# A Perceiver block on one core: retention and feed-forward one tile further behind attention, and no products of a constant tile

## The chip, the core and the metric

The kernel runs on one core of one Trainium2 chip. The core has five engines, each with its own queue of instructions, which it works off in order: TensorE (PE; its weight loads are PEld in the profile), VectorE (DVE), ScalarE (ACT), GpSimd (POOL) and SyncE (SP), which here only starts DMA transfers. The engines wait for each other by semaphores. The metric is the device time of one launch in microseconds (us).

## The reference, cut to what matters

One block of a network over 32 sequences of 32 positions with 256 channels each (x), and for each sequence a context of 257 rows with 192 channels:

```python
# cross attention, 16 heads of 16, over LayerNorm(x) and the context
scores = einsum('bhid,bhjd->bhij', q, k) * scale; attn = softmax(where(mask, scores, -max))
x1 = x + (attn @ v) @ Wo
# retention: LayerNorm, RMS norm, q k v ff = x_ @ w_qkvff.T, xpos rotation, causal decay per head,
# group norm of the result, times a SiLU gate, projection, plus a gelu branch through w_ff
x2 = x1 + LayerNorm(x1) + ...
# feed-forward: gelu(LayerNorm(x2) @ W1t.T + b1) @ W2t.T + b2, W1t and W2t rounded to -1, 0, 1
out = x2 + ...
```

Every matrix product that matters is done in pairs or triples of 16-bit products (a high part and a low part), so one product of the reference is two or three on PE.

## The kernel before, in words

The 1024 rows are cut into T = 8 tiles of 128 rows, four sequences each. Attention of a tile goes through the four sequences b: `context_transposed`, `keys`, `values`, four `scores` (one for each group g of four heads), two `probs_transposed` and two `attend` (the product of probabilities and values). One sequence's stages pass from PE to ACT (high part, exponential), to DVE (low part, mask) and to POOL. The rest of a tile is some twenty stages with two-letter names, one behind the other: OT, WO (output projection), TR, QK, GA, VR, FFN (the products of retention), T2, ST, Y (the retention itself), ACCff, YT, ACC (its output), T3, Ha, Hb, O2 (feed-forward). Each name exists on every engine that has a part in it; POOL's parts are called `norm`, `nrm_`, `residual`, `qk_sum`, `v_blocks`, `r_queries`, `gates`, `y_rstd_`, `ffn_norm`, `out_bias`, `low_a`, `low_b`. Weights are transposed on PE in 14 jobs (`weights`) during tiles 0 and 1.

The order of the work is written out by hand, for each engine apart: `step(t)` lists the stages of a period with their tile (attention of tile t, and, for example, WO of tile t - 1 and Y of tile t - 2), and the table `moved` says which stages are taken out of that list and played right behind another one; `runner` (line 72) puts both together. Nothing else decides the order; whatever stands in a queue waits for what stands ahead of it. The last tile uses banks of PSUM of its own (`LAST`, line 285). `keep_busy` (line 429) multiplies a tile of ones into a bank nobody reads, 18 times ahead of the first work and 27 times in the tail. The attention output of a tile, `o_c`, is one buffer, written by POOL's `output_scaled` and read by OT.

## Time and profile before

| what | us |
|---|---|
| median of 3 runs | 378.57 |
| lowest, highest | 377.15, 381.22 |
| the profiled execution | 379.79 |
| its span, first to last instruction | 378.0 |

Busy time in the span: PE 340.6 us, DVE 293.4, ACT 248.8, POOL 240.9. The busy share of an engine in a stretch of the span is read from the windows view; what an instruction waited for stands in brackets in the timeline; the chain of waits is the sequence of work that ended last, followed back from the end. PE's instructions overlap: one lasts longer than the distance to the next, so the time that PE needs for many of them is their number by the distance of two starts, not by their length. The stretches below are cut where PE starts the first scores of a tile: tile 0 at 18.27 us, tile 1 at 66.25, tile 2 at 95.13, tile 3 at 132.80, tile 4 at 170.38, tile 5 at 207.96, tile 6 at 245.92, tile 7 at 285.18; the last `attend` ends at 328.20.

### The profile page before, as it was taken

What the parts mean: (1) busy time and instruction counts of PE and PEld (TensorE: products, weight loads), DVE (VectorE), ACT (ScalarE), POOL (GpSimd) and SP (SyncE); (2) the same over time, 40 slices, a digit from 0 to 9 for tenths busy, and PEclk for the clock granted to TensorE, in tenths of its full rate; (3) what the DMA queues carried; (4) which work ended last, traced back from release to release, by engine and by line L of the source; (5) the groups of instructions that cost most, each with busy time, mean ns of one, the idle gap of its engine ahead of it and who ended that gap; (6) DMA issues with size and microseconds to landing.
All of it is one profiled execution on the core that took longest, in us unless ns stands there. A gap on an engine that the chain in (4) does not pass through costs nothing.

```text
span 378.0 us, 11825 instructions
## 1 busy us (share of the span) xinstructions
PE 340.6 (90%) x4193; PEld 268.9 (71%) x4193; DVE 293.4 (78%) x859; ACT 248.8 (66%) x634; POOL 240.9 (64%) x394
## 2 busy tenths in 40 slices
PE   7777767999999999999999999999999999678774
PEld 3555556787788878787879787878887878456543
DVE  1535887889998799879987998799879978765543
ACT  2436965897895988598859885988587559314102
POOL 1632188446984888488848884888488767624450
PEclk9898958999999999999999999999999999998889
DMA  6299645111210301030103010311020000000000
GB/s 190 75 281 260 131 78 123 48 30 33 59 50 9 80 19 44 12 91 21 41 10 90 22 39 11 90 26 29 12 62 16 16 2 3 16 0 2 16 0 15
DMA packets 33337, 20.32 MB, mean 54 GB/s; under 512 B 12704, under 2 KB 32384, under 8 KB 33280
## 3 DMA queue, kind: packets, MB, share of 16 engines
q1 hardware_dynamic: 32832, 19.18, 19.4%
q8 instruction: 34, 0.56, 0.6%
q10 hardware_dynamic: 448, 0.39, 0.4%
q14 instruction: 23, 0.19, 0.2%
HBM read 18.47 MB, written 1.10 MB: 52 GB/s over the span
## 4 chain that ended last, share of the span: by engine, by line
PE 63%; issue 11%; DVE 10%; POOL 8%; ACT 6%; SPq 1%; DMA 1%; DVEq 0%; POOLq 0%; ACTq 0%
PE p_pt L500 6%; PE p_r L731 4%; PE p_s L485 3%; POOL w_t L1750 3%; PE p_r L580 2%; PE p_ct L445 2%; PE p_r L528 2%; PE p_kv L457 2%; PE p_kv L469 2%; PE p_r L549 2%; PE p_o L517 2%; PE p_r L742 2%; PE p_s L487 2%; PE p_s L486 2%; PE p_kv L473 2%
## 5 line engine op out<-in xcount | busy, mean ns | idle before, releaser
L983 ACT ACTIVATE prob_raw<-sm,neg_max 128x257 f32<-128x257 f32 x128 | 64.4, 505 | 4.1 <-DVE neg_max L1250 3.6
L1227 DVE SCALAR_TENSOR_TENSOR p_lo<-p_pt,p_hi 128x512 f16<-128x512 f32 x64 | 43.7, 683 | 15.2 <-ACT p_hi L949 14.8
L1250 DVE CUSTOM_DVE_ANT_0 sm<-p_s,mask_b 128x257 f32<-128x257 f32 x128 | 50.8, 420 | 4.6 <-PE p_s L487 3.7
L949 ACT ACTIVATE p_hi<-p_pt 128x512 f16<-128x512 f32 x64 | 38.1, 596 | 15.2 <-PE p_pt L500 14.6
L500 PE MATMUL p_pt<-ident,prob_raw 128*128 128x128 f32 x256 | 41.2, 284 | 4.8 <-DVE p_lo L1227 3.8
L500 PEld LDWEIGHTS p_pt<-ident,prob_raw 128*128 128x128 f32 x256 | 29.0, 144 | 11.7 <-issue 8.2
L1684 POOL TENSOR_TENSOR c<-ctx_s,c 128x384 f16<-128x384 f32 x32 | 31.2, 976 | 6.0 <-ACT c L949 5.9
L1272 DVE COPY o_raw<-p_o 32x64 f32<-32x64 f32 x128 | 27.8, 217 | 7.0 <-PE p_o L519 4.0
L517 PE MATMUL p_o<-v_s,p_hi 128*128 128x64 f16 x256 | 29.3, 195 | 3.5 <-DVE p_lo L1227 1.8
L949 ACT ACTIVATE v_s<-p_kv 128x512 f16<-128x512 f32 x32 | 19.2, 601 | 19.9 <-PE p_kv L473 19.8
L518 PE MATMUL p_o<-v_s,p_hi 128*128 128x64 f16 x256 | 29.2, 194 | 0.0
L519 PE MATMUL p_o<-v_s,p_lo 128*128 128x64 f16 x256 | 29.2, 194 | 0.0
L517 PEld LDWEIGHTS p_o<-v_s,p_hi 128*128 128x128 f16 x256 | 23.9, 99 | 5.9 <-issue 5.7
L949 ACT ACTIVATE c_t<-p_ct 128x768 f16<-128x768 f16 x32 | 26.0, 813 | 0.5 <-PE p_ct L445 0.5
L1227 DVE SCALAR_TENSOR_TENSOR k_lo<-p_kv,k_hi 128x512 f16<-128x512 f32 x32 | 22.0, 688 | 5.5 <-ACT k_hi L949 5.5
L983 ACT ACTIVATION_READ_ACCUMULATOR prob_raw<-sm,neg_max 128x1 f32 x128 | 24.7, 193 | 0.0
L1227 DVE SCALAR_TENSOR_TENSOR v_s<-p_kv,v_s 128x512 f16<-128x512 f32 x32 | 21.9, 686 | 3.5 <-ACT v_s L949 3.3
L485 PE MATMUL p_s<-k_hi,qbd_hi 64*128 64x257 f16 x128 | 20.5, 284 | 4.1 <-POOL qbd_lo L1730 1.5
L518 PEld LDWEIGHTS p_o<-v_s,p_hi 128*128 128x128 f16 x256 | 23.4, 99 | 0.7
L1813 POOL TENSOR_TENSOR y_rstd<-y_ve,halves 128x16 f32<-128x16 f32 x8 | 23.3, 2915 | 0.7
L519 PEld LDWEIGHTS p_o<-v_s,p_lo 128*128 128x128 f16 x256 | 23.4, 99 | 0.0
L1702 POOL TENSOR_TENSOR last_pv<-vl,prob_raw 128x64 f32<-128x64 f32 x32 | 9.8, 305 | 19.9 <-ACT prob_raw L983 19.8
(309 smaller groups left out, 1216.5 us busy)
## 6 DMA issues: line engine op xcount, KB each, us to landing
ctx_s<-in_ctx SPq DMA_DIRECT2D x32, 192.0 KB, 3.2
mask_b<-mask_dram SPq DMA_DIRECT2D x32, 64.2 KB, 3.1
w_n<-in_w SPq DMA_DIRECT2D x2, 1024.0 KB, 12.5
qkvff_n<-in_qkvff SPq DMA_DIRECT2D x1, 1280.0 KB, 7.5
xq<-in_x SPq DMA_DIRECT2D x8, 128.0 KB, 3.1
xr<-in_x SPq DMA_DIRECT2D x8, 128.0 KB, 2.9
out<-qkvff_n SPq DMA_DIRECT2D x8, 128.0 KB, 2.3
vl<-vl_dram SPq DMA_DIRECT2D x4, 224.0 KB, 5.5
```

Source lines behind the costliest of these rows:

```text
L485: mm(o, qbd_hi[rows, m, b, :, :], k_hi[rows, par, m, :], start=True, stop=False)
L500: last = nc.tensor.transpose(p_pt[:, at:at + P], prob[:, par, 2 * pair + i, P * j:P * j + P], ident[:, :])
L517: mm(o, p_hi[:, pair, 2 * i + j, :], v_s[:, b, j, g, 0, :], start=(j == 0), stop=False)
L518: mm(o, p_hi[:, pair, 2 * i + j, :], v_s[:, b, j, g, 1, :], start=False, stop=False)
L519: last = mm(o, p_lo[:, pair, 2 * i + j, :], v_s[:, b, j, g, 0, :], start=False, stop=(j == 1))
L949: return nc.scalar.activation(o, i, ACT.Copy, scale=scale)
L983: nc.scalar.activation(prob[:, par, g, :], sm[:, g, :], ACT.Exp, bias=neg_max[:, g:g + 1], scale=-1.0, accum_out=sums[:, b, g:g + 1]).then ...
L1227: return v.scalar_tensor_tensor(out=o, in0=x, scalar=scale, in1=high, op0=ALU.mult, op1=ALU.subtract)
L1250: v.tensor_tensor_reduce(sm[:, g, :], p_s[half][:, 0:M], mask_b[:, b, :], -(HD ** -0.5), HUGE, ALU.add, ALU.min, neg_max[:, g:g + 1]).then ...
L1272: v.tensor_copy(o_raw[rows, par, :, :], own).then_inc(sem("o_taken"), 1)
L1684: g_.tensor_tensor(c_16[:, par, :, CC:], ctx_s[:, b, :, :], c_16[:, par, :, 0:CC], ALU.subtract).then_inc(sem("lo_done"), 1)
L1813: g_.tensor_tensor(y_rstd[:, :], y_ve[:, :], halves[:, 0, :], ALU.pow).then_inc(sem("y_rstd_ready"), 1)
```

## The change

Retention and feed-forward stages stand one tile further behind attention: WO of tile t - 2 (it was t - 1) in the period of tile t, Y of t - 3 (it was t - 2), and so on. Since OT now comes later, `o_c` is a ring of three outputs, which lie in `qkvff_n`, free by then. All `moved` tables are new, and so is the order of the loads on SP, which are functions in a table of their own now. The products of the constant tile are gone. In the last tile the spread of the queries (`last_r_queries`) is done by four copies on ACT instead of two products on DVE, and the sum of the rotated halves is taken on DVE instead of POOL.

```diff
@@ run_steps, tiles
-        filler = sb("filler", [P, 512], F16)
-        o_c = sb("o_c", [P, TB, 64])
+        o_c = qkvff_n[:, 3:6, :].rearrange("p i (b n) -> p i b n", b=TB)
@@ SP: the order of the loads (each is a function)
+                (load_context, 0, 0): [(load_mask_bytes,), (load_ident,)],
+                (load_context, 0, 1): [(load_masks,), (load_wq,), (load_xq, 0), (load_last,),
+                                       (load_value_weights,), (load_context, 0, 2), (store_mask,),
+                                       (load_qkvff,), (load_vectors,), (load_mask, 0, 0),
+                                       (store_last_values,), (load_mask, 0, 1), (load_ffn,), (load_gated,)],
+                (load_mask, 0, 2): [(load_first_values,)],
...
+                (load_context, 2, 3): [(load_wo,)],
+                (load_mask, 7, 2): [(store, 3), (load_mask, 7, 3)],
+                (load_xr, 5): [(load_mask, 7, 1)],
@@ PE
-            def keep_busy(o, n):
-                for _ in range(n):
-                    mm(o[:, :], filler[:, 0:P], filler[:, :], start=True, stop=True)
...
-                last = heads_transposed(bank(u, "OT"), [o_c[:, b, :] for b in range(TB)])
+                last = heads_transposed(bank(u, "OT"), [o_c[:, u % 3, b, :] for b in range(TB)])
...
-            keep_busy(p_o, 18)
@@ PE, moved, the last rows
-                (scores, 7, 3, 3): [(attend, 7, 2, 0), (Y, 6)],
-                (OT, 7): [(YT, 6)],
-                (TR, 7): [(T3, 6), (Ha, 6)],
-                (T2, 7): [(VR, 7)],
-                (Y, 7): [(FFN, 7), (ACCff, 7)],
+                (TR, 6): [(attend, 7, 3, 0), (attend, 7, 3, 1), (QK, 6)],
+                (GA, 6): [(OT, 7), (T3, 5), (WO, 7), (VR, 6)],
+                (FFN, 6): [(Ha, 5), (Hb, 5)],
+                (T2, 6): [(O2, 5), (TR, 7)],
+                (ST, 6): [(GA, 7)],
+                (Y, 6): [(QK, 7)],
+                (T2, 7): [(FFN, 7), (YT, 6)],
+                (ST, 7): [(ACC, 6)],
+                (Y, 7): [(T3, 6), (Ha, 6), (Hb, 6), (YT, 7)],
+                (ACC, 7): [(O2, 6), (T3, 7), (Ha, 7), (Hb, 7), (O2, 7)],
@@ PE, step
-                run(ST, t - 2)
+                run(ST, t - 3)
-                run(WO, t - 1)
+                run(WO, t - 2)
@@ ACT
+            def last_r_queries():
+                act.wait_ge(sem("qk_t_ready"), T)
+                act.wait_ge(sem("st_done"), T - 1)
+                act.wait_ge(sem("masks_in"), 32)
+                for a in range(A):
+                    last = copy(rbd[:, :, :, a, :], qk_t[:, 0:2, :].rearrange("p m (b r) -> p m b r", b=TB),
+                                head_mask[:, a:a + 1])
+                last.then_inc(sem("rbd_ready"), 1)
@@ DVE, QK
+                if u + 1 == T:
+                    dve.wait_ge(sem("qk_taken"), 3 * T)
+                    dve.wait_ge(sem("t2_done"), u)
+                    v.tensor_tensor(qk[:, :, :].rearrange("p k n -> p (k n)"), qk_cos[:, :], qk_sin[:, :], ALU.add
+                                    ).then_inc(sem("qk_ready"), 1)
@@ POOL, output_scaled
-                need(pool, sem("ot_done"), t)
-                g_.tensor_tensor(o_c[:, b - 1:b + 1, :].rearrange("p b (g n) -> p (b g) n", g=G),
+                need(pool, sem("ot_done"), t - 2)
+                if t == 0:
+                    pool.wait_ge(sem("job_done"), 6)
+                g_.tensor_tensor(o_c[:, t % 3, b - 1:b + 1, :].rearrange("p b (g n) -> p (b g) n", g=G),
@@ POOL, moved, tile 0
-                (last_key, 0, 2): [(last_value, 0, 0), (rms_scaled,)],
-                (queries, 0, 3): [(wo_scaled,)],
-                (last_key, 0, 3): [(q_norm, 1)],
+                (queries, 0, 0): [(rms_scaled,)],
+                (queries, 0, 1): [(last_key, 0, 2), (half_weights,), (last_key, 0, 3), (q_norm, 1)],
+                (last_key, 1, 2): [(wo_scaled,)],
```

Three places show how the instructions moved. POOL in tile 0, before, from the values of the context's last row to tile 1's norm (wo is the output projection, q_ve and q_rstd the norm of x):

```order
L1702 TENSOR_TENSOR last_pv<-vl,prob_raw 128x64
L1843 TENSOR_SCALAR rms_up<-rms 128x2
L1730 TENSOR_TENSOR qbd_hi<-q_hi,head_mask 128x2x128
L1730 TENSOR_TENSOR qbd_lo<-q_lo,head_mask 128x2x128
L1847 TENSOR_SCALAR wo<-wo 128x512
L1692 COPY k_hi<-kl_hi 128x2
L1693 COPY k_lo<-kl_lo 128x2
L1676 TENSOR_SCALAR q_ve<-q_mv 128x1
L1678 TENSOR_TENSOR q_rstd<-q_ve,halves 128x1
```

and now:

```order
L2005 TENSOR_SCALAR gn_w<-gn_w 128x2
L2006 TENSOR_SCALAR gn_b<-gn_b 128x2
L1856 COPY k_hi<-kl_hi 128x2
L1857 COPY k_lo<-kl_lo 128x2
L1840 TENSOR_SCALAR q_ve<-q_mv 128x1
L1842 TENSOR_TENSOR q_rstd<-q_ve,halves 128x1
L1896 TENSOR_TENSOR qbd_hi<-q_hi,head_mask 128x2x128
L1896 TENSOR_TENSOR qbd_lo<-q_lo,head_mask 128x2x128
L1866 TENSOR_TENSOR last_pv<-vl,prob_raw 128x64
```

The scaling of wo is gone from here (it stands in tile 1), the norm of tile 1's x is two sequences earlier, and the scaled group-norm weights gn_w, gn_b stand ahead of it. SP's queue at the start, before (mask_b is one sequence's mask, spread over all partitions; qkvff_n the large weight matrix):

```order
L355 DMA mask_dram<-mask_all 32x257
L333 DMA mask_b<-mask_dram 128x257 x4
L362 DMA vl_dram<-v_last 32x256
L367 DMA vl<-vl_dram 32x4x64 x4
L338 DMA xq<-in_x 128x256
L373 DMA rms<-in_rms 128x2x1
L374 DMA qkvff_n<-in_qkvff 128x10x256
```

and now:

```order
L371 DMA mask_dram<-mask_all 32x257
L391 DMA rms<-in_rms 128x2x1
L392 DMA qkvff_n<-in_qkvff 128x10x256
L427 DMA b_gate<-in_b_gate 64x1x1 x4
L427 DMA gn_w<-in_gn_w 64x1x1 x4
L427 DMA gn_b<-in_gn_b 64x1x1 x4
L334 DMA mask_b<-mask_dram 128x257
L375 DMA vl_dram<-v_last 32x256
```

The large weights and twelve small vectors went ahead of the first mask. ACT behind the last exponential of the program, before (x_hi is TR's part, w_n the gelu of Ha and Hb, ff_g that of FFN, squares the first step of the RMS norm):

```order
L949 ACTIVATE p_hi<-p_pt 128x512
L1032 ACTIVATE squares,sum_sq<-xn 128x256
L949 ACTIVATE f_hi<-p_r 128x256
L949 ACTIVATE x_hi<-p_ct 128x512
L1019 ACT_TABLE_LOAD
L1019 ACTIVATE w_n<-p_r,b 128x128 x8
L949 ACTIVATE vr<-p_s 128x256
L1043 ACTIVATE gate_th<-gate_b 128x256
```

and now:

```order
L1023 ACTIVATE p_hi<-p_pt 128x512
L1023 ACTIVATE x_hi<-p_r 128x512
L1023 ACTIVATE f_hi<-p_r 128x256
L1119 ACTIVATE gate_th<-gate_b 128x256
L1023 ACTIVATE vr<-p_r 128x256
L1130 ACT_TABLE_LOAD
L1130 ACTIVATE ff_g<-p_r 128x512
L1095 ACTIVATE w_n<-p_r,b 128x128 x4
L1108 ACTIVATE squares,sum_sq<-xn 128x256
```

Before, the tail began with tile 7's squares; now stages of tiles 6 and 5 (x_hi to w_n) stand ahead of them.

## Rows read from the trace of the kernel before

**Rows 1.** Windows, all engines: stretch in us, busy us (instructions), granted clock, DMA.
```profile
0.00:18.27 18.27, 13.57 (x65) 7.86 (x65) 5.92 (x15) 6.71 (x11) 7.72 (x18) 0.91 0.49 135
18.27:66.25 47.98, 35.72 (x311) 26.73 (x311) 32.48 (x88) 30.15 (x77) 23.41 (x37) 0.82 0.71 173
66.25:95.13 28.88, 28.20 (x344) 22.86 (x343) 25.85 (x84) 24.18 (x65) 15.51 (x32) 1.00 0.14 37
...
170.38:207.96 37.58, 37.41 (x510) 30.94 (x509) 33.21 (x103) 29.35 (x77) 28.91 (x49) 1.00 0.15 41
...
285.18:328.20 43.02, 40.01 (x590) 31.70 (x588) 36.55 (x113) 28.90 (x74) 30.66 (x44) 1.00 0.04 11
328.20:378.00 49.80, 34.63 (x325) 23.75 (x321) 24.61 (x51) 9.20 (x26) 18.32 (x22) 0.89 0.02 6
```

**Rows 2.** Timeline, PE: start us, length, line, tiles, shape, count.
```profile
200.08 0.27 PE L458 MATMUL p_kv<-c_t,wkv_lo 128*128 128x256 f16 x1
200.19 0.27 PE L459 MATMUL p_kv<-c_t,wkv_hi 128*128 128x256 f16 x1
...
202.17 0.22 PE L678 MATMUL p_r<-x_hi,qkvff_hi 128*128 128x128 f16 x1
202.23 0.22 PE L679 MATMUL p_r<-x_hi,qkvff_lo 128*128 128x128 f16 x1
```

**Rows 3.** Chain of waits, 170 to 208 us: start, length, engine, tile, line.
```profile
177.99 0.62 PE p_r L706 x32
...
180.61 0.58 PE p_r L717 x32
...
198.38 0.22 PE p_r L625
...
199.03 0.44 PE p_pt L500 x4
201.23 0.22 PE p_r L558 x2
```

**Rows 4.** Chain of waits, 0 to 80 us: one weight job on PE.
```profile
67.31 0.45 PE p_r L788 x8
```

**Rows 5.** Timeline, PE, start of the program: the constant tile's products.
```profile
1.44 5.96 PE L433 MATMUL p_o<-filler 128*128 128x512 f16 x18 [1.44 <-DVE filler L1546]
```

**Rows 6.** Timeline, POOL, tile 0: in brackets idle us, ended by whom.
```profile
36.93 1.52 POOL L1847 TENSOR_SCALAR wo<-wo 128x512 f32<-128x512 f32 x1 [5.47 <-DMA wo<-in_wo]
...
46.81 0.22 POOL L1676 TENSOR_SCALAR q_ve<-q_mv 128x1 f32<-128x1 f32 x1 [7.99 <-DVE q_mv L1279]
```

**Rows 7.** Timeline, SP's queue, start of the program: DMA issues.
```profile
11.34 1.76 SPq L333 DMA_DIRECT2D mask_b<-mask_dram  x4
...
18.92 0.47 SPq L374 DMA_DIRECT2D qkvff_n<-in_qkvff  x1
```

**Rows 8.** Lines of POOL after the last attention product: busy us, mean ns.
```profile
L1813 POOL TENSOR_TENSOR y_rstd<-y_ve,halves 128x16 f32<-128x16 f32 x2 | 5.8, 2916 | 0.2
L1750 POOL TENSOR_TENSOR w_t<-w_n,w_t 128x512 f16<-128x512 f32 x2 | 2.5, 1280 | 0.0
L1786 POOL TENSOR_TENSOR w_n<-vr,batch_mask 128x1024 f32<-128x1024 f32 x1 | 2.3, 2343 | 0.0
```

**Rows 9.** Timeline, DVE, tail.
```profile
348.19 3.86 DVE L1452 TENSOR_TENSOR w_n<-scratch,head_mask 128x512 f32<-128x512 f32 x2
```

**Rows 10.** Timeline, ACT, tail.
```profile
348.12 0.38 ACT L949 ACTIVATE vr<-p_s 128x256 f32<-128x256 f32 x1 [1.51 <-PE p_s L627]
```

**Rows 11.** Chain of waits, tail.
```profile
346.78 0.67 PE p_kv L692 x4
...
356.04 0.42 ACT y_sq L1060
...
368.31 0.45 PE p_s L558 x2
...
375.45 0.42 DVE qkvff_n L1385
```

More of the change, by code:

```diff
@@ L89, in run_steps @@
 def run_steps(engine, step):
-    for t in range(T + 3):
+    for t in range(T + 4):
         step(t)
@@ new lines, in _ @@
+            run = runner(moved, [])
+            def step(t):
+                run(load_mask, t, 0)
+                run(load_context, t + 1, 0)
+                run(load_mask, t, 1)
+                run(load_context, t + 1, 1)
+                run(load_mask, t, 2)
+                run(load_xq, t + 2)
+                run(load_context, t + 1, 3)
+                run(load_xr, t - 2)
+                run(load_context, t + 1, 2)
+                run(load_mask, t, 3)
+            for t in range(-2, T + 2):
+                step(t)
@@ new lines, in _ @@
+                (scores, 2, 3, 1): [(GA, 0)],
+                (attend, 2, 1, 1): [(FFN, 0)],
+                (probs_transposed, 2, 2, 1): [(T2, 0)],
+                (keys, 3, 1): [(ST, 0)],
+                (context_transposed, 4, 0): [(YT, 0), (attend, 3, 0, 1), (keys, 3, 3)],
+                (scores, 3, 2, 3): [(context_transposed, 4, 1)],
+                (FFN, 1): [(T3, 0)],
+                (probs_transposed, 3, 2, 1): [(Ha, 0)],
+                (values, 4, 0): [(Hb, 0)],
+                (keys, 4, 1): [(O2, 0)],
@@ L1017, in hidden @@
                 act.wait_ge(sem("h_done"), 2 * u + 1 + first // 4)
+                if u == 0 and first == 0:
+                    act.wait_ge(sem("tab_in"), 16 * 6)
                 for m in range(4):
@@ L1214, in step @@
+                run(probs_high, t, 2, 1)
+                run(values_high, t + 1, 0)
+                run(exps, t, 3, 2)
                 run(probs_high, t, 3, 0)
                 run(exps, t, 3, 3)
-            for t in range(-1, T + 2):
+                run(keys_high, t + 1, 1)
+                run(context_taken, t + 1, 2)
+            for t in range(-1, T + 3):
                 step(t)
@@ L1907, in _ @@
+                run(output_scaled, t, 1)
+                run(last_key, t + 1, 0)
+                run(last_value, t, 2)
+                run(context_low, t + 1, 3)
+            for t in range(-2, T + 3):
                 step(t)
```

917 lines of the change are left out of this document (516 added, 401 removed).

## The prediction

> **What bounds the kernel now.** I read the windows first, then PE's timeline, the chains of waits, and last the queues of POOL, SP, DVE and ACT at the two ends of the program.
>
> In the windows [rows 1] the period of tile 4 shows PE busy 37.41 of 37.58 us, at full clock, DVE 33.21, ACT 29.35, POOL 28.91. Tiles 2 to 6 all take 37.6 to 39.3 us between their first scores, so PE sets the pace there: a period is as long as the PE work in it. Tile 1 is shorter (28.88) because retention and feed-forward have not begun; PE is busy 28.20 of it, but DVE 25.85 and ACT 24.18, not far behind. Tile 0's stretch is different: 47.98 us, no engine above 35.72, DMA at 0.71, granted clock 0.82. The tail of 49.80 us is the chain of tile 7's own retention and feed-forward, each engine busy for a part of it (DVE 24.61, ACT 9.20, POOL 18.32 and PE 34.63, of which 27 products of the constant tile are work nobody needs). Tile 7's stretch has 40.01 of 43.02.
>
> PE's price list: two products of 256 columns start 0.11 us apart, of 128 columns 0.06 [rows 2] (0.056 in longer series); from the chain, ST is 0.62, Y 0.58, one product of 512 columns 0.22, four transposes 0.44, T3 0.22 [rows 3], and a weight job of eight transposes 0.45 [rows 4]. The numbers of products per stage are the code's.
>
> I take the span apart at the same cuts: the start (18.27), tile 0's stretch (47.98), from tile 1's first scores to the last product of attention (328.20 - 66.25 = 261.95), the tail (49.80).
>
> **Middle, 261.95 us.** One tile further behind attention means that a tile's worth of stages slides off the right end of this stretch, into the tail. In the new table these stand behind the last attend and stood ahead of it before: QK of tile 6 (6 x 0.22 = 1.3), GA (12 x 0.056 = 0.7), VR (6 x 0.11 = 0.7), FFN (24 x 0.056 = 1.3), T2 (four products, like four transposes) 0.44, ST 0.62, Y 0.58, and of tile 5 T3 0.22, Ha and Hb (32 x 0.056 = 1.8), O2 (16 x 0.11 = 1.8): together 9.4 us. Three weight jobs (3 x 0.45 = 1.35) go from tile 1's stretch to tile 0's, and half a us of attention comes the other way. PE's work here falls by 10.2 us, and as PE is the bound, so should the time: **-10**.
>
> Nothing else may take PE's place for that. By the same prices PE's work in tile 1's stretch goes from 29.2 to 26.5, in tile 2's from 37.9 to 28.5, in tile 3's from 38.4 to 36.6, in tile 4's to 35.8, and in tile 7's from 39.1 to 46.1. So tiles 1 and 2 lose 12 us and tile 7 gets 7 more. Tile 2's stretch becomes what tile 1's is now: attention with next to nothing beside it, which passed in 28.88 us with ACT at 24.18 and DVE at 25.85 [rows 1]. That is why I expect it at about 29.5, and the gain whole. If tiles 1 and 2 fell by only half, since ACT and DVE with their order inside a sequence have no more than 3 us to give, the term is -4. If tile 7's stretch also filled its 3 us without PE work (43.02 - 40.01), it is -13.
>
> The ring of three outputs lets `output_scaled` of a tile wait for OT of three tiles before; the one buffer waited for OT of the tile before. With OT two periods behind, three buffers keep that wait as slack as it is: nothing. The stores of output follow the new order on SP, some behind a mask's load; a load for a tile two ahead has a period of slack: nothing, with a few us if one comes late.
>
> **Tile 0's stretch, 47.98 us.** Its PE work is 27 us at full clock; the rest is waiting. The row of wo shows POOL standing 5.47 us for the weights' transfer before it may scale them, and 7.99 us later for the norm of tile 1's x, with all of POOL's queue behind it [rows 6]. In the change wo is loaded later and scaled in tile 1's period, the norm comes two sequences earlier, and what DVE makes of it starts earlier. Not all of 5.47 + 7.99 = 13.5 us is on the path, as DVE (32.48 busy) and ACT (30.15) have to work in this stretch too. Back to back at DVE's 32.48 with gaps of two us is a floor of about 34: -14. Against it stands SP: a DMA issue takes 1.76 / 4 = 0.44 us [rows 7], the first mask was issued at 11.34 us; now it has the vectors and qkvff_n, which was issued at 18.92, ahead of it. Some seven or eight more issues are 3.3 us, so 14.5 us or so, and its bytes queue behind the 1.3 MB of qkvff_n at the stretch's 173 GB/s (7.6 us). First scores need no mask; the first exponential does. If that lands 4 us late and nothing else is gained, +4. I take **-5**, about the one wait removed outright, 5.47, nearer to what the rows show than either end.
>
> **Start, 18.27 us.** Without the 18 products (5.96 us, from 1.44 on [rows 5]) nothing is taken off the path: PE waits for data anyway. They kept PE active ahead of the first real work. The stretch's granted clock is 0.91 [rows 1], so 18.27 x 0.09 / 0.5 = 3.3 us of it at the lower level (1.2 GHz) and the rest at 2.4. PE's other work in it is 13.57 - 5.96 = 7.6 us. Some of that, up to 5 us, may take twice as long now; most of it waits for transfers. **+1**, between 0 and +5.
>
> The Trainium skill, page "TensorE: Matmul & The Clock Gate", section "What's actually happening", holds that the throttled clock is the default and activity is what releases it, so that a PE which stops computing falls to half rate. That speaks against this part of the change. By that rule the start would get the +5 and the tail more, the third rival below; by the rows alone, where the clock fell in the tail (0.89) in spite of 27 such products, the effect is small.
>
> **Tail, 49.80 us.** Taken away: the query spread on DVE, 3.86 us [rows 9], becomes four copies on ACT; one of 128 x 256 takes 0.38 [rows 10], so 4 x 0.38 = 1.5, a gain of 2.3; the sum on DVE instead of POOL saves about 0.7 by my estimate. The 27 products (27 x 0.22 = 5.8 of PE) stood in waits, so their leaving gives PE room, not time. Added: 9.4 us of PE work and its followers. PE had 34.63 - 5.8 = 28.8 of 49.80, it has about 38 after: still room. POOL is the engine to watch, since its order is fixed: ahead of tile 7's pieces now stand tile 6's group norm (2.9), its spread of v (2.3) and the low parts of tile 5 (2.5) [rows 8]. POOL's load goes from 18.3 to some 30 of 50. On tile 7's path I count one spread of v (2.3), the low parts (2.5) and half of O2 of tile 5 (0.9), 5.7 in all, against 3.0 saved: **+3**. Bounds: -3 (all added work hidden), +15 and more (rival four).
>
> **Sum.** 378.0 + 1 - 5 - 10 + 3 = 367.0 us of span. The profiled execution is 379.79, 1.8 above its span, so 368.8; and it lies 1.2 above the median of 378.57. **Predicted: 367.5 us**, 2.9% faster. Less than 1% is about what a measurement cannot tell here, as three runs spread from 377.15 to 381.22.
>
> **Rivals.**
> 1. *Early tiles bound by others.* Tiles 1 and 2 do not shrink with their PE work: the middle gives -4 or -5 instead of -10, time 372.5 to 373. For it: in tile 1's stretch DVE is at 25.85 and ACT at 24.18 of 28.88. Against: PE at 28.20 of 28.88 there leaves them no wait of their own to show.
> 2. *Tile 0 opens up.* POOL's two waits were both on the path; 48 us become 36 to 40, a term of about -11, time 361. For it: the sum of 13.5 us in [rows 6]. Against: DMA at 0.71 and the masks behind qkvff_n.
> 3. *The clock.* Without the constant tile PE works at 1.2 GHz through the start (+5, not +1), and a further 11 us of the tail, as long as it has now (49.80 x 0.11 / 0.5), go to the lower level; with PE busy 0.7 of the time that stretches about 4.5 us of work. 367.5 + 4 + 4.5 = 376. For it: each fall of the clock before came after PE had idled. Against: the middle, at 1.00, does not need the products.
> 4. *Slower: the tail in series.* Behind the last attend three tiles are open. Each queue is worked in its written order; if tile 6's retention and tile 5's feed-forward do not lie in tile 7's waits but ahead of it, the tail grows by them. Their lengths by tile 7's own: T2 to y_sq, 346.78 to 356.04, 9.3 us, and T3 to the last sum, 368.31 to 375.87, 7.6 us [rows 11]: +16.9 on top of +3. 367.5 + 16.9 = 384.4. It decides (slower by over 1%, 382.4) once the tail is 17.9 us longer, beyond 67.7 us. For it: POOL and ACT have stages of tile 6 ahead of tile 7's squares. Against: the sequences of attention in the last period give tile 6's early stages time, and PE has 12 us of room.
> 5. *The change does nothing.* Were the period set by the chain through an engine other than PE, moving work back would leave the middle as it is; 37.41 busy of 37.58 excludes this nearly.
>
> **How the numbers follow.** The forecast's own case (363 to 372) has 0.45; rival 1 0.20; rival 2 0.17; rival 3 0.10; rival 4 0.07; rival 5, with 378, 0.01. The range reaches from rival 2 to rival 3: 360 to 377. Faster by over 1% (below 374.8): the first three and little of rival 3, less their upper ends, 0.80. Within 1%: most of rival 3, the upper end of rival 1, rival 5, and a milder tail in series, 0.11. Slower: rival 4 and late stores or masks with it, 0.09.
>
> **What the new profile would show.** Right: from tile 1's first scores to the last attend 252 us; the stretches of tiles 1 and 2 both below 30 us with PE above 26 busy; a period of tiles 3 to 5 as long as its PE work; tile 0's stretch 43 us, POOL without a wait on wo; the tail 53 us, four copies of 0.4 us where 3.86 stood. Wrong for the middle: tile 2's stretch above 33 us with PE idle against ACT or DVE. Wrong for tile 0: DVE or ACT waiting for DMA of mask_b after 18 us. The clock: a mean below 0.8 in the start or the tail. The tail in series: tile 7's T2 more than 30 us behind the last attend, where it stood 18.6 behind (346.78 - 328.20), ended by POOL or ACT with stages of tile 6 ahead.

## The result

Over 20 runs each the changed kernel takes 374.5 us (median; 371.65 to 377.84) and the kernel before 379.25 (376.25 to 382.65). The ratio is 0.987, with a 95% interval of 0.984 to 0.990: 1.3% faster, where 2.9% was forecast. The time lies in the forecast range (360 to 377), the size does not hold: 367.5 was 7 us too low.

The profiled execution has a span of 374.7 us, 3.3 less than before. The medians differ by 4.8: this execution, at 376.54 us, is 2 us above its median, and its tail is the longest seen of this kernel (below, with `e13_a_same`). The view of windows of the changed kernel, cut at the same events as before (columns: stretch; its length; busy us of PE, PEld, DVE, ACT, POOL with their instructions; granted clock; DMA share; GB/s); the first row is the start, then the stretches of tiles 0, 1, 2, 3, 4 and 7, and the tail:

```profile
0.00:22.83 22.83, 10.50 (x51) 7.62 (x52) 5.61 (x14) 7.13 (x12) 7.61 (x21) 1.00 0.61 169
22.83:63.49 40.66, 31.75 (x320) 23.74 (x321) 31.94 (x88) 30.46 (x76) 20.59 (x36) 0.92 0.53 148
63.49:89.78 26.29, 26.01 (x324) 21.15 (x323) 23.79 (x78) 23.04 (x62) 14.98 (x35) 1.00 0.50 97
89.78:118.54 28.76, 28.43 (x347) 22.95 (x347) 25.67 (x83) 25.36 (x66) 18.30 (x34) 1.00 0.16 43
118.54:156.46 37.92, 36.95 (x493) 29.69 (x492) 32.78 (x100) 28.96 (x76) 27.05 (x48) 1.00 0.14 37
156.46:192.22 35.76, 35.76 (x468) 28.63 (x467) 30.87 (x99) 26.30 (x68) 26.48 (x45) 1.00 0.16 43
...
268.59:319.10 50.51, 47.73 (x666) 37.80 (x664) 42.11 (x129) 32.55 (x83) 33.88 (x51) 1.00 0.06 18
319.10:374.75 55.65, 41.35 (x468) 31.66 (x464) 30.39 (x69) 15.37 (x43) 28.33 (x33) 0.85 0.03 8
```

Against [rows 1], by the four terms of the forecast:

| term | before | after | difference | forecast |
|---|---|---|---|---|
| start, to the first scores | 18.3 | 22.8 | +4.6 | +1 |
| tile 0's stretch | 48.0 | 40.7 | -7.3 | -5 |
| middle, tile 1's first scores to the last attend | 261.8 | 255.6 | -6.2 | -10 |
| tail | 50.0 | 55.7 | +5.7 | +3 |
| span | 378.0 | 374.7 | -3.3 | -11 |

(Here and below the cut between middle and tail is the start of the last product of attention, some 0.1 us from the prediction's.)

**Start.** PE's timeline of the changed kernel (start us, length, line, tiles, shape, count; in brackets idle us and what ended it):

```profile
8.60 0.28 PE L837 MATMUL p_r<-ident,last_n 32*128 32x32 f32 x1 [8.60 <-DMA last_n<-in_ctx]
...
19.57 0.42 PE L497 MATMUL p_kv<-c_t,wkv_hi 128*128 128x256 f16 x1
19.78 0.42 PE L498 MATMUL p_kv<-c_t,wkv_lo 128*128 128x256 f16 x1
...
20.87 0.27 PE L499 MATMUL p_kv<-c_t,wkv_hi 128*128 128x256 f16 x1
20.98 0.27 PE L500 MATMUL p_kv<-c_t,wkv_lo 128*128 128x256 f16 x1
```

Products of 256 columns start 0.21 us apart at 19.6 and 0.11 apart, as in [rows 2], from 20.8 on: what PE did before that ran at the lower level, 1.2 GHz. The granted clock of that window is printed as 1.00 all the same; the record begins with the first change, at 20.7 us, so for a start the spacing of products must be read, not the clock column. In the kernel before, after the 18 products of [rows 5], the same products were 0.11 apart already at 15.5. That is as the Trainium skill has it, "TensorE: Matmul & The Clock Gate", section "What's actually happening": throttled by default, released by activity.

**Middle.** Two things lengthen it. The first is in the products of `scores`. Each group of four heads takes three products, which use 64 of PE's 128 rows. Where the scores of two groups on different halves stand directly behind each other, their products start in pairs and six pass in the time of three. PE's timeline of the changed kernel, tile 3:

```profile
118.54 0.29 PE L525 MATMUL p_s<-k_hi,qbd_hi 64*128 64x257 f16 x2
118.66 0.28 PE L526 MATMUL p_s<-k_lo,qbd_hi 64*128 64x257 f16 x2
118.77 0.28 PE L527 MATMUL p_s<-k_hi,qbd_lo 64*128 64x257 f16 x2
118.98 0.28 PE L497 MATMUL p_kv<-c_t,wkv_hi 128*128 128x256 f16 x1
...
128.14 0.28 PE L525 MATMUL p_s<-k_hi,qbd_hi 64*128 64x257 f16 x1
...
128.57 0.70 PE L587 MATMUL p_r<-wo,o_t 128*128 128x256 f32 x2
```

Two groups took 0.44 us (118.54 to 118.98), one group by itself 0.43 (128.14 to 128.57), because WO stands between it and its partner. The old `step` on PE keeps the sixteen groups of a tile in eight pairs; the new one (counting sequence and group) parts (1, 2) from (1, 3), which pairs with (2, 0) now, and leaves (2, 3), (3, 0) and (3, 1) alone between other stages. In tiles 1 to 7, 4 of 112 groups stood alone before, all in tile 7, and 24 do now. PE's busy time on these products alone (length of the stretch, PE busy, clock), before, in tile 3's stretch and in the whole middle:

```profile
132.80:170.38 37.58, 4.10 (x49) 1.00 0.15 41
66.25:328.04 261.79, 29.66 (x336) 1.00 0.13 35
```

and now:

```profile
118.54:156.46 37.92, 5.42 (x48) 1.00 0.14 37
63.49:319.08 255.59, 34.91 (x336) 1.00 0.16 39
```

The second is waits. Waits of PE in tile 3's stretch, and in tile 7's (who waited for whom: us in total, times, longest), both of the changed kernel:

```profile
PE p_r L661 <- DVE f_lo L1423: 1.0, 1, 1.0
```

```profile
PE p_r L773 <- DVE y_t L1548: 1.0, 1, 1.0
PE p_r L748 <- DVE st L1509: 0.5, 1, 0.5
PE p_r L587 <- DVE o_t L1409: 0.5, 1, 0.5
PE p_r L653 <- DVE x L1556: 0.3, 2, 0.2
```

Stages of retention between the last sequences of attention (ACC, Y, WO) wait for DVE, whose queue holds attention's own work too. But PE waited before the change as well: all waits of 0.2 us or more that this view lists for the middle are 4.2 us before and 5.0 now, in tile 7 2.8 (with one of 0.2 on POOL) and 2.7.

### The profile page after: what moved, and what is told of

Its sections match the earlier page's. It is cut to its first block, busy times and chain, and to the rows that moved or that the text cites. A ratio compares the mean times of both kernels' runs of the same rounds, so it can differ in the third digit from the quotient of the medians.

```text
span 374.7 us, 11736 instructions
## 1 busy us (share of the span) xinstructions
PE 334.0 (89%) x4148; PEld 265.1 (71%) x4148; DVE 288.8 (77%) x857; ACT 248.1 (66%) x636; POOL 235.3 (63%) x393
## 4 chain that ended last, share of the span: by engine, by line
PE 65%; DVE 8%; POOL 8%; issue 6%; ACT 2%; DVEq 0%; POOLq 0%; ACTq 0%
PE p_pt L540 7%; PE p_s L525 4%; PE p_r L762 2%; PE p_ct L485 2%; PE p_o L557 2%; PE p_r L568 2%; PE p_kv L509 2%; PE p_s L527 2%; PE p_s L526 2%; PE p_r L698 2%; PE p_kv L497 2%; PE p_o L559 2%; PE p_r L699 2%; PE p_o L558 2%; PE p_r L618 2%
## 5 line engine op out<-in xcount | busy, mean ns | idle before, releaser
L1359 DVE CUSTOM_DVE_ANT_0 sm<-p_s,mask_b 128x257 f32<-128x257 f32 x128 | 51.8, 419 | 10.2 <-PE p_s L527 8.2
L540 PE MATMUL p_pt<-ident,prob_raw 128*128 128x128 f32 x256 | 40.0, 279 | 2.4 <-DVE p_lo L1336 1.9
L1848 POOL TENSOR_TENSOR c<-ctx_s,c 128x384 f16<-128x384 f32 x32 | 29.5, 922 | 17.4 <-ACT c L1023 17.3
L540 PEld LDWEIGHTS p_pt<-ident,prob_raw 128*128 128x128 f32 x256 | 27.9, 141 | 6.2 <-issue 4.1
L525 PE MATMUL p_s<-k_hi,qbd_hi 64*128 64x257 f16 x128 | 23.3, 284 | 5.1 <-POOL qbd_lo L1896 4.0
L1023 ACT ACTIVATE k_hi<-p_kv 128x512 f16<-128x512 f32 x32 | 19.1, 598 | 8.9 <-PE p_kv L501 8.7
```

What stands on the lines that cost most here:

```text
L525: mm(o, qbd_hi[rows, m, b, :, :], k_hi[rows, par, m, :], start=True, stop=False)
L540: last = nc.tensor.transpose(p_pt[:, at:at + P], prob[:, par, 2 * pair + i, P * j:P * j + P], ident[:, :])
L1023: return nc.scalar.activation(o, i, ACT.Copy, scale=scale)
L1359: v.tensor_tensor_reduce(sm[:, g, :], p_s[half][:, 0:M], mask_b[:, b, :], -(HD ** -0.5), HUGE, ALU.add, ALU.min, neg_max[:, g:g + 1]).then ...
L1848: g_.tensor_tensor(c_16[:, par, :, CC:], ctx_s[:, b, :, :], c_16[:, par, :, 0:CC], ALU.subtract).then_inc(sem("lo_done"), 1)
```

## The experiments

All ratios are to the kernel before, run on the same chip, with 95% intervals. "After" is the changed kernel, 0.987 over 20 runs.

### The constant tile's products, one end at a time

Put back at the start of the changed kernel (`e1_a_start`; the tile of ones and the helper are left out here, as in the diffs below):

```diff
+            pe.wait_ge(sem("filler_ready"), 1)
+            keep_busy(p_o, 18)
             last_transposed()
```

> The changed kernel with the 18 products of a constant tile put back ahead of its first work (tail without them). Theory 'cold start': in the changed kernel PE's products of 256 columns start 0.21 us apart until 20.6 us and 0.11 apart after that, where before they were 0.11 apart from 15.5 on, so the first scores came at 22.83 instead of 18.27 us. With the 18 products the first scores should come at 19.5 to 20, and the run should take about 3 us less than the changed kernel (ratio to before about 0.979). Rival 'late loads': the first scores are late because last_n's load and the masks stand further back on SP (PE's first product at 8.60 instead of 7.33); then the first scores stay at 22 to 23 and the time at 0.987. Third possibility: scores earlier, but tile 0's stretch grows by as much, since it waits for transfers; time 0.987.

Ratio 0.983 (0.979 to 0.987), 373.26 us, not clear of the 0.987 without them. First scores at 22.26 instead of 22.83: the loads' rival was right on that, and the forecast -3 did not come. PE's timeline shows why the products were of little use:

```profile
1.44 6.63 PE L478 MATMUL p_o<-filler 128*128 128x512 f16 x18 [1.44 <-DVE filler L1660]
...
9.96 0.48 PE L850 MATMUL p_r<-last_t,prob_raw 128*128 128x32 f32 x2 [1.68 <-DVE last_t L1640]
```

PE then stood for last_t, and the full clock that they had brought was lost as the real work began. The window from 10.1 to 20.3 us has a granted clock of 0.50, half rate:

```profile
10.10:20.30 10.20, 9.21 (x42) 6.53 (x43) 2.86 (x7) 3.00 (x7) 2.70 (x7) 0.50 0.54 144
```

Put into the waits of the tail (`e2_a_tail`), 38 products into banks that nobody reads at that time:

```diff
-                (T2, 6): [(O2, 5), (TR, 7)],
-                (ST, 6): [(GA, 7)],
+                (T2, 6): [(fill_a,), (O2, 5), (TR, 7)],
+                (ST, 6): [(fill_b,), (GA, 7)],
-                (T2, 7): [(FFN, 7), (YT, 6)],
+                (T2, 7): [(FFN, 7), (fill_c,), (YT, 6)],
-                (Y, 7): [(T3, 6), (Ha, 6), (Hb, 6), (YT, 7)],
-                (ACC, 7): [(O2, 6), (T3, 7), (Ha, 7), (Hb, 7), (O2, 7)],
+                (Y, 7): [(fill_d,), (T3, 6), (fill_e,), (Ha, 6), (Hb, 6), (YT, 7)],
+                (ACC, 7): [(O2, 6), (fill_g,), (T3, 7), (Ha, 7), (Hb, 7), (O2, 7)],
```

> The changed kernel with 38 products of a constant tile put in PE's waits of the tail, none at the start. Theory 'clock in the tail': the granted clock of the tail (0.85 in 55.5 us, before 0.89 in 49.8) comes back to 0.9 or more and the tail gets 2 to 3 us shorter, ratio about 0.981. Rival 'order': the tail is 5.7 us longer because tile 6's and tile 5's stages are worked ahead of tile 7's; the clock makes no difference, tail 55 to 56 us, ratio 0.987 or, where the products get in the way, up to 0.992.

0.985 (0.982 to 0.989), 374.01 us, all six runs between 373.4 and 374.6. The window of its tail:

```profile
319.76:372.71 52.95, 43.00 (x507) 29.98 (x503) 30.78 (x69) 15.18 (x43) 28.54 (x33) 1.00 0.03 9
```

52.95 us at full clock, 2.7 less than the 55.65 at 0.85. In the medians this does not show: 0.985 is not clear of 0.987.

The same from the other side, the kernel before without its 18 products at the start (`e3_b_nostart`) and without its 27 in the tail (`e4_b_notail`), each the calls of `keep_busy` left out:

> The kernel before without the 18 products at the start, all else as it was. Theory 'cold start': products at half rate up to about 16 us or later, first scores at 20.5 to 21.5 instead of 18.27, time 0 to 3 us longer (1.000 to 1.008), less than that if tile 0's stretch absorbs it. Rival 'late loads': first scores at 18.3, ratio 1.000.

1.001 (0.998 to 1.005). First scores at 19.84, 1.6 us later, and products of 256 columns 0.11 apart from 17.3 us on, not from 15.5; the time did not show it beyond the noise.

> The kernel before without the 27 products in the tail. Theory 'clock in the tail': granted clock of the tail down from 0.89 to about 0.8, the tail 2 to 4 us longer, 1.005 to 1.01. Rival: they changed nothing, 1.000, or they stood in the way, 0.998.

1.015 (1.011 to 1.020): more than either theory gave. The window of its tail, against 49.80 us at 0.89 in [rows 1] (50.0 from the start of the last product):

```profile
328.85:383.45 54.60, 33.93 (x303) 25.06 (x299) 24.58 (x51) 9.31 (x26) 18.55 (x22) 0.75 0.02 6
```

So the products that "nobody needs" were worth 4.6 us of the tail before the change (54.6 against 50.0), and 6.0 us in the medians. That the change could drop them cheaply because 9.4 us of real work went into the same tail is likely, but no run shows it by itself.

Was the profiled tail of 55.65 us typical? The changed kernel once more, unaltered (`e13_a_same`):

> The changed kernel once more, unaltered, on the same chip as the next three, so that they can be compared with it directly and not over the kernel before only. All theories: ratio 0.984 to 0.990; first scores at 22.8; the tail without a constant tile 52.7 to 55.7 us, depending on how much of it falls on the lower clock level (6.8 to 17.1 us in the profiles so far).

0.991 (0.987 to 0.995), 375.13 us. The tail of this execution:

```profile
319.84:372.60 52.76, 37.69 (x469) 28.73 (x465) 30.86 (x69) 15.26 (x43) 28.31 (x33) 0.94 0.03 9
```

The same instructions in 52.7 us (the window ends 0.05 us behind the last one) at a clock of 0.94. The tail has several lengths by how much of it falls to the lower level. The profiles of all runs here that leave the tail as it is: 52.7 to 52.9 us at 0.94 in seven of them, 53.7 at 0.90, 54.5 at 0.87, 55.6 and 55.7 at 0.85. With the 38 products it is 53.0 in all four, so at 1.00 it is no shorter than at 0.94, and the first profile caught the longest form.

### Does PE set the pace of the middle?

Ten more products of 512 columns in each period of tiles 1 to 6 (`e5_a_pad`), and in tile 7's alone (`e17_a_pad7`, with `t == 7`):

```diff
             def keys(t, b):
+                if b == 2 and 1 <= t <= 6:
+                    keep_busy(p_kv, 10)
```

> The changed kernel with 10 more products of a constant tile (10 x 0.216 = 2.2 us of PE work) in each of the periods of tiles 1 to 6, ahead of the keys of the third sequence. It measures whether PE's work sets the length of each stretch of the middle. Theory 'PE binds everywhere in the middle': each of the six stretches grows by 2.2 us, tiles 1 and 2 too, 13 us in all (ratio 0.987 + 0.034 = 1.02). Rival 'others bind the early tiles': tiles 1 and 2 (26.3 and 28.8 us) and tile 3 (37.9 for a nominal 2 us less work) take part of the 2.2 us in waits that are there, and grow by under 1.2 us each, while tiles 4 to 6 grow by 2.2.

1.025 (1.018 to 1.031). Windows of the stretches of tiles 1 to 3:

```profile
66.35:94.80 28.45, 28.16 (x333) 22.13 (x333) 23.77 (x78) 23.03 (x62) 14.16 (x33) 1.00 0.48 90
94.80:125.71 30.91, 30.58 (x358) 23.95 (x357) 25.64 (x83) 25.35 (x66) 18.30 (x34) 1.00 0.15 40
125.71:165.43 39.72, 38.75 (x504) 30.50 (x503) 32.53 (x100) 28.98 (x76) 27.21 (x48) 1.00 0.14 36
```

26.29, 28.76 and 37.92 grew by 2.16, 2.15 and 1.80 for 2.16 us of products; tiles 4 to 6 by 2.14, 2.25 and 1.98. The early tiles are bound by PE as well; only tile 3's wait took in 0.4 us of the added work.

> The changed kernel with 10 more products of a constant tile (2.16 us of PE) in tile 7's period alone, ahead of the keys of its third sequence. In the run with such products in tiles 1 to 6 those stretches grew by 2.15 us each (tile 3 by 1.8); tile 7 was left out. Theory 'PE binds there too and the waits come on top of it': tile 7's stretch grows from 50.5 by 2.1 us. Rival 'in the last period the order of DVE's queue binds in places': it grows by 0 to 1.2 us, since PE has 4 us of waits in the last two sequences which take the products in.

0.994 (0.990 to 0.998). Tile 7's stretch:

```profile
267.97:320.58 52.61, 49.71 (x676) 38.83 (x674) 42.09 (x129) 32.58 (x83) 33.88 (x51) 1.00 0.07 17
```

50.5 became 52.6, +2.1. PE's waits in tile 7 are not slack that takes work in: they stand behind PE's own earlier work, through DVE, and move with it.

Two attempts to take such a wait away, each one stage of DVE moved. In tile 3 (`e9_a_t3`):

```diff
-                (mask_scores, 3, 3, 1): [(T3, 0)],
+                (mask_scores, 3, 3, 0): [(T3, 0)],
```

> The changed kernel with one stage of DVE moved: in tile 3's period the low part of tile 0's feed-forward input (T3 of tile 0) goes ahead of the mask of one more score. In the changed kernel PE stood 1.14 us there at QK/VR of tile 1, ended by DVE's f_lo; the stretch took 37.92 us where PE has 2 us less to do than before. Theory 'a wait of the new order ate it': the stretch of tile 3 falls to about 36.9, all others stay, time 1 us less (0.984). Rival 'the wait only moves to the next thing in DVE's queue': 37.5 to 37.9, ratio 0.987.

Tile 3's stretch fell from 37.92 to 37.58, tile 4's stayed at 35.8, the wait for f_lo from 1.0 to 0.6 us; the time, 0.991 (0.988 to 0.995), shows nothing. In tile 7 (`e16_a_yt`):

```diff
-                (norm, 6): [(YT, 5)],
+                (y_norm, 5): [(YT, 5)],
```

> The changed kernel with one stage of DVE moved in tile 7's period: the gate times the normed output of tile 5 (YT) goes ahead of the norm of tile 6, for which PE stood 1.2 us before its last product of retention there. Theory 'the middle lost time to waits inside the last sequence of attention': tile 7's stretch from 50.5 to 49.5, time 1 us less. Rival 'as in tile 3, where moving a stage gave 0.35 of 1.14 us: the wait turns up at the next stage': 50.0 to 50.5.

Neither theory: tile 7's stretch grew, from 50.5 to 51.4. Waits of PE there:

```profile
PE p_r L773 <- DVE y_t L1548: 1.0, 1, 1.0
PE p_r L653 <- DVE x L1556: 0.8, 2, 0.7
```

The wait for y_t stayed at 1.0, and the one for x grew from 0.3 to 0.8. Ratio 0.989 (0.984 to 0.994). Neither trial puts a pair of scores together again; no run here does.

### What opened tile 0, and what closed the start

The kernel before with wo loaded and scaled late (`e8_b_wo`), the one step on which the forecast's -5 rested:

```diff
-                (queries, 0, 3): [(wo_scaled,)],
+                (last_key, 1, 2): [(wo_scaled,)],
```

> The kernel before with one part of the change alone: wo loaded behind all other weights and scaled in tile 1's period (POOL's L1847, which waited 5.47 us for wo with POOL's queue behind it). Theory of the prediction 'the wait on wo was on the path': tile 0's stretch falls from 48.0 to about 43 us, time about 5 us less (0.987). Rival 'it was covered': POOL waits 8 us for DVE's q_mv right behind it anyway, tile 0's stretch stays at 47 to 48 us, ratio 1.000, and the gain of 7.3 us there has come from the order of the other stages.

1.001 (0.997 to 1.005), so a gain of 5 us is excluded: the rival. POOL's timeline has in the place of [rows 6]:

```profile
44.82 0.22 POOL L1676 TENSOR_SCALAR q_ve<-q_mv 128x1 f32<-128x1 f32 x1 [13.70 <-DVE q_mv L1279]
```

5.47 + 7.99 of idle became 13.70: the whole wait was for DVE, and the transfer hid in it. (Start and tile 0 together took 63.6 us in this profile, against 66.3, with tile 0's stretch at a clock of 0.89 and not 0.82. Such sums differ by 2 to 3 us between executions, below, and the ratio shows no gain.) In the changed kernel DVE's q_mv itself comes earlier:

```profile
36.76 0.22 POOL L1840 TENSOR_SCALAR q_ve<-q_mv 128x1 f32<-128x1 f32 x1 [1.31 <-DVE q_mv L1388]
```

The changed kernel with the large weights loaded late again (`e10_a_qkvff`):

```diff
-                                       (load_qkvff,), (load_vectors,), (load_mask, 0, 0),
-                                       (store_last_values,), (load_mask, 0, 1), (load_ffn,), (load_gated,)],
+                                       (load_vectors,), (load_mask, 0, 0),
+                                       (store_last_values,), (load_mask, 0, 1), (load_qkvff,), (load_ffn,), (load_gated,)],
```

> The changed kernel with the large weights qkvff_n loaded behind the twelve vectors and the first two masks again, as late as before (issue at about 18 us instead of 8.9). Theory 'the early load lets the weight jobs fill tile 0's waits': PE meets its first weight job at 21 us with nothing loaded and stands for the transfer (about 7.7 us from issue), first scores 4 us or more later or tile 0's stretch 4 us longer: start plus tile 0 at 67 to 70 us instead of 63.5, ratio 1.0. Rival 'the early load is worth nothing and delays the masks': start plus tile 0 at 62.5 to 63.5, ratio 0.985.

0.9995 (0.995 to 1.004): the whole gain of the change gone. First scores at 25.11, tile 0's stretch 42.07, together 67.2 against 63.5 (64.3 in the profile of `e13_a_same`). PE's wait at its first weight job:

```profile
PE p_r L791 <- DMA qkvff_n<-in_qkvff: 3.0, 1, 3.0
```

The early load of qkvff_n, which the forecast counted as a danger to the masks, is what the new order of the weight jobs stands on.

Then the start itself. last_n and x loaded earlier (`e6_a_last`), with that the queries' product ahead of the second context transposition (`e7_a_order`), both with the 18 products:

```diff
-                (load_context, 0, 0): [(load_mask_bytes,), (load_ident,)],
-                (load_context, 0, 1): [(load_masks,), (load_wq,), (load_xq, 0), (load_last,),
+                (load_context, 0, 0): [(load_ident,), (load_last,), (load_mask_bytes,)],
+                (load_context, 0, 1): [(load_xq, 0), (load_masks,), (load_wq,),
@@ e7_a_order alone: PE, ACT
-                (context_transposed, 0, 1): [(Q, 0)],
+                (XT, 0): [(context_transposed, 0, 0)],
+                (Q, 0): [(context_transposed, 0, 1)],
-                (context_taken, 0, 0): [(last_key_high,), (XT, 0)],
+                (context_high, 0, 1): [(last_key_high,), (XT, 0)],
```

> The changed kernel with the 18 products at the start and with last_n's and the first x's loads put forward on SP (last_n directly behind the identity). In the run with the 18 products alone PE reached full clock at 6.7 us, waited from 8.1 to 9.96, and fell back to half rate from 10.1 to 20.3, with the first scores at 22.26. Theory 'the products help only if the real work follows on them': last_n's products start at 7.3 us or before, the full clock holds to 12 us or more, first scores at 19 to 20, time 2 to 3 us below the changed kernel (0.98). Rival 'order on PE and ACT': the first scores hang on queries' product behind the second context transposition; they come at 21 to 21.5 and the time is 0.984.

> As the one with the loads put forward, and the queries' product ahead of the second context transposition on PE, x's transposed copy ahead of the context's on ACT, as before the change. Theory 'loads and warm clock': this adds 0.5 us at most. Rival 'order': first scores at 18.5 to 19 only here, 1 to 2 us earlier than with the loads alone. In both, what the time gains is what the first scores gain, unless tile 0's stretch (40.7 us) is held by transfers and grows instead.

0.984 (0.980 to 0.988) and 0.980 (0.975 to 0.986); first scores at 22.49 and 20.97. In the first, last_n's products came at 6.9 us, but the next ones waited for wv:

```profile
10.40 0.38 PE L850 MATMUL p_r<-last_t,prob_raw 128*128 128x32 f32 x2 [3.22 <-DMA prob_raw<-in_wv]
```

With wv first and last_t's copies still behind x's norm on DVE, everything else added (`e12_a_best`: also the products in the tail and tile 3's stage):

> Everything that helped, put on the changed kernel: the weights of the last rows, last_n and x loaded first on SP (before the change wk/wv had landed at 6.9 us, now at 9.8), queries' product ahead of the second context transposition, 18 products of a constant tile at the start and 38 in the tail, and the moved stage of DVE in tile 3. Theory 'start = wv load + order + cold PE': first scores at 18.0 to 18.7 instead of 22.8, tile 0's stretch 41, tail 53: about 368 us, ratio 0.972. Rival 'the earlier start is taken back by tile 0's stretch, which waits for qkvff_n and the masks': that stretch 44 to 45, time 371.5 to 372, ratio 0.98.

0.987 (0.983 to 0.990), first scores at 22.19: both theories missed the queue that held it. Its PE waits 4.29 us on DVE:

```profile
11.97 0.38 PE L849 MATMUL p_r<-last_t,prob_raw 128*128 128x32 f32 x2 [4.29 <-DVE last_t L1658]
```

DVE's x norm needs POOL, POOL stood for mask_u, whose load now came last. With last_t's copies put ahead of x's norm on DVE (`e14_a_early`, with the order of `e7_a_order` and the 18 products; `e15_a_early_tail` has the 38 in the tail too):

```diff
-                (load_context, 0, 0): [(load_mask_bytes,), (load_ident,)],
-                (load_context, 0, 1): [(load_masks,), (load_wq,), (load_xq, 0), (load_last,),
-                                       (load_value_weights,), (load_context, 0, 2), (store_mask,),
+                (load_context, 0, 0): [(load_ident,), (load_value_weights,), (load_last,), (load_xq, 0), (load_mask_bytes,)],
+                (load_context, 0, 1): [(load_wq,), (load_masks,), (load_context, 0, 2), (store_mask,),
@@ DVE
-                (q_norm, 0): [(last_taken,), (last_values,), (wkv_low,), (last_key_low,)],
+                (q_stats_, 0): [(last_taken,)],
+                (q_norm, 0): [(last_values,), (wkv_low,), (last_key_low,)],
```

> The changed kernel with the start as before the change: loads of wv, last_n, x first on SP; on DVE the copies of last_t ahead of x's norm (in the last trial they stood behind it, which waits on POOL and so on mask_u's load: PE stood 4.29 us for them); the queries' product ahead of the second context transposition; 18 products of a constant tile at the start. qkvff_n stays early. Theory 'the start is lost in this chain of loads and queues': first scores at 18 to 19 us, 4 us less than the changed kernel, time 3.5 to 4 us less. Rival 'qkvff_n's 1.3 MB keeps tile 0 waiting whatever the first scores do': tile 0's stretch grows from 40.7 to 44, time unchanged within 1 us.

0.986 (0.980 to 0.991), 374.58 us. The first two windows:

```profile
0.00:16.91 16.91, 13.52 (x69) 7.22 (x69) 6.04 (x15) 7.01 (x11) 6.90 (x20) 1.00 0.70 189
16.91:64.08 47.17, 34.76 (x321) 25.37 (x321) 32.02 (x88) 31.03 (x76) 21.08 (x37) 0.86 0.51 141
```

First scores at 16.9, earlier than in any other kernel here, and tile 0's stretch longer by as much: 64.1 together, as in the changed kernel (63.5 and 64.3 in two profiles). In this execution the earlier start bought nothing, with more of tile 0's stretch at the lower level (0.86 against 0.92).

> The same with 38 products of a constant tile in the tail. Theory 'clock in the tail': against the one without them 0.5 to 2 us less in the median, and a narrower spread of the runs, as the tail no longer takes one of several lengths; the tail 52.9 us with under 1 us at the lower level. Rival: the tail at full clock is no shorter (52.9 against 52.7 at 6.8 us of the lower level), median equal.

0.981 (0.977 to 0.986), 371.97 us. Its profile has 18.22 + 42.61 = 60.8 us up to tile 1, with the same instructions in the same order as the last one's 64.1: this part differs by 3 us between executions, here with tile 0's stretch at 0.92. Its tail is 53.0. So what an earlier start is worth hangs on the execution: nothing in one, 3 us in the other.

### The spread of the queries, and the best version

The changed kernel with the last spread on DVE (`e11_a_rbd`), the function of the kernel before in the place of the four copies on ACT:

> The changed kernel with the last spread of the queries on DVE again (two products of 3.86 us together) instead of four copies on ACT (1.5 us by the prediction's estimate). Theory: tail longer by 2.3 us, ratio 0.993. Rival 'it is covered': ST of tile 7 waits for other things as long, tail 55.7 as in the changed kernel; or longer than 2.3 (3 to 4 us) since tile 6's group norm stands behind it on DVE.

0.995 (0.991 to 0.998), 376.8 us, a tail of 53.97 against the 52.7 of `e13_a_same` at the same clock, 0.94: 1.3 us. ACT's and DVE's timelines of the changed kernel:

```profile
343.71 1.70 ACT L1023 ACTIVATE w_n<-scratch,head_mask 128x256 f32<-128x256 f32 x4 [1.24 <-DVE scratch L1466]
```

```profile
343.59 2.08 DVE L1533 TENSOR_TENSOR y_n<-y_ctr,y_rstd 128x256 f32<-128x256 f32 x1
```

POOL's beside it, and DVE's of this experiment:

```profile
343.50 1.89 POOL L1954 TENSOR_TENSOR w_n<-vr,batch_mask 128x1024 f32<-128x1024 f32 x1
```

```profile
343.23 2.83 DVE L1569 TENSOR_TENSOR w_n<-scratch,head_mask 128x512 f32<-128x512 f32 x2
345.98 0.41 DVE L1532 TENSOR_TENSOR y_n<-y_ctr,y_rstd 128x256 f32<-128x256 f32 x1
```

The four copies are 1.70 us as costed (1.5), but DVE's y_n, which is next on the path, took 2.08 us in place of 0.41. And the spread on DVE takes 2.83 us here, not the 3.86 of [rows 9].

The start of `e7_a_order` with the 38 products in the tail (`e18_a_order_tail`):

> The changed kernel with last_n and x loaded earlier, the queries' product ahead of the second context transposition, 18 products of a constant tile at the start and 38 in the tail: the start of the fastest run so far (0.980) with the tail kept at full clock. Theory 'start plus tile 0 near 62, tail at 53 always': median 371 to 372, ratio 0.979, spread of the runs under 3 us. Rival: as the one without products in the tail, 372.4, ratio 0.980 to 0.983, since a tail at full clock is 52.95 us and one with 6.8 us at the lower level 52.7.

0.979 (0.974 to 0.983), 371.86 us (369.56 to 373.24): the fastest here, 0.8% under the changed kernel's 0.987, and its interval clear of the 0.991 (0.987 to 0.995) of `e13_a_same`. It is not separated from `e7_a_order` (0.980) or `e15_a_early_tail` (0.981). Start and tile 0 took 59.4 us in its profile (first scores at 18.98), and 62.0 in that of `e7_a_order`, with the same start.

## Why the prediction was wrong

The forecast change of -11 us came out at -3.3 in the profiles and -4.8 in the medians. Step by step:

**Middle: -10 forecast, -6.2 measured. This is the step that failed most, by a term mis-sized.** It is not chance: the middle takes 255.1 to 255.6 us in all profiles of the changed kernel that add nothing to it and leave tile 7's order alone. The bound was right: e5 and e17 show PE's work passing into the time of every stretch. Rival 1, other engines binding in the early tiles, did not happen (26.29 us against 26.5 of work, 28.76 against a forecast of 29.5), though its 372.5 lies nearer to the result than mine. What failed is the pricing "by the same prices" behind "and as PE is the bound, so should the time". Counted in both traces from each product's start to the next start, waits included, the products of scores took 26.1 us of the middle before and 30.7 now, +4.5; all others together took 235.7 and 224.9, -10.7, which is the work that was forecast to leave. I had counted attention's products as unchanged. Their number is, their price is not: ten pairs of score groups were parted, 0.43 us each, 4.3 of the 4.5. This is counted in the two traces; no run put the pairs together again. The waits for DVE are the smaller part: by name they grew from 4.2 to 5.0 us, 1.0 of it new in tile 3's stretch. Tile 7's 3 us without PE work, which I had taken as a possible gain, stayed (2.8 us in the view of windows) and took no added work in. Moving one stage of DVE gave 0.3 us once and cost 0.9 the other time.

**Start: +1 forecast, +4.6 measured.** The bound of +5 was right, the choice in it wrong. "Most of it waits for transfers" was argued from the old order of loads; I had looked at the masks and qkvff_n on SP and not at wv, last_n and mask_u, which had moved too. The clock's part is 1.6 us by e3 in the kernel before, and 0.6 by e1 in the changed one; the rest are loads and their order. What the start is worth stays open: 5.9 us less in e14 gave nothing in that profile and 0.5 us between the medians of e13 and e14, which is inside their spread, but start and tile 0 together take 62.0, 60.8 and 59.4 us in the profiles of e7, e15 and e18, where the changed kernel takes 63.5.

**Tile 0's stretch: -5 forecast, -7.3 measured, for another reason.** The step "POOL no longer waits for wo" fell in e8: 0 us, the wait passed to q_mv. The gain needs the earlier load of qkvff_n (e10, 2.9 to 3.7 us on start and tile 0 together). How the rest divides between the weight jobs beside the first scores, the norm that comes earlier and the clock was not taken apart: the stretch's granted clock went from 0.82 to 0.92, so some 17 us of it were at the lower level before and 7 now, by the working of the prediction. Start and tile 0 are better read as one: -4 forecast, -2.8 measured, with 3 us of difference between executions.

**Tail: +3 forecast, +5.7 in the profiled execution, +2.8 in e13's.** The size was right for the tail's shorter form, 52.7 to 53 us against a forecast of 53, and in part by luck: of the 3.0 us that the sum took off, the spread of the queries gave 1.3 (e11) and not 2.3, so the added work must have cost less than the 5.7 that the sum put on. Rival 4 did not come; T2 of tile 7 starts 23 us behind the last attend (342.29 - 319.1), with 30 as the mark. What the term lacked is the clock, 0 to 3 us of it by the execution. The sentence that the 27 products' leaving "gives PE room, not time" fell for the kernel before, where e4 puts 4.6 us on them. I took a clock of 0.89 "in spite of 27 such products" for a sign that they did little; without them it was 0.75. Rival 3 had this mechanism in the tail and was given 0.10; its +5 at the start came mostly for another reason, the loads and their order. The rule of the Trainium skill that was weighed against the row and set aside was the better guide to the tail.

The chances were put 0.80 on faster by over 1%, which is what happened, by little.

## What to carry to other kernels

- "The engine is busy 37.41 of 37.58 us" prices the removal of work where the order stays. When the order changes too, price the work that stays as well: see which products passed beside each other in the old order, and whether the new one still keeps them together (here 0.43 us for each pair parted, 10 pairs). Waits on other engines come on top (here 1.0 us in one new place).
- An idle gap in a queue names the wait that ended it, not the only one. Before it is booked as a gain, look at what the next instruction in the queue would have waited for: 5.47 + 7.99 became 13.70.
- Idle work that keeps TensorE's clock up is judged by taking it out, not by the clock that is seen with it in. Here it was worth 4.6 us in one tail, 0 to 3 in the other, and at the start no more than 1.6.

## What the runs showed of the hardware

- Two groups of scores, three products of 64 rows and 257 columns each, took 0.44 us on different halves of PE's rows when they stood directly behind each other, and one such group by itself took 0.43.
- One kernel, same instructions: a tail of 55.65 us at a granted clock of 0.85 and of 52.7 at 0.94. At 1.00, with filling products, 52.95. This chain of dependent work had room for some of the lower level and then paid for the rest.
- DVE's product of 128 x 256 values with both inputs in SBUF took 0.41 us alone (in `e11_a_rbd`, with POOL idle) and 2.08 while POOL ran a product of 1.89 us at the same time (POOL's w_n at 343.50). The Trainium skill, "SBUF — State Buffer", section "SBUF: two separate sides", describes a port pair which the two engines share as a lock, where the loser waits. The trace agrees: y_n started 0.09 us behind POOL's product and ended 0.28 behind it. Moving work from DVE to ACT there exposed DVE's next instruction to POOL.
